# A cross-attention and mixture-of-experts kernel: head reordered, norms on VectorE, gathers of token blocks issued at other tiles

### Which function is being tuned?

```python
def attention(logits, features, Wq, bq, Wk, bk):
    query = einsum('bnc,dc->bnd', features, Wq) + bq
    key = einsum('bnc,dc->bnd', features, Wk) + bk
    prob = softmax(einsum('bnd,bmd->bnm', query, key), axis=-1)
    return einsum('bln,bmn->blm', logits, prob)

def ffn(x):                                  # 1024 tokens
    scores = softmax(x @ gate_w.T)           # 16 experts
    _, indices = top_k(scores, 4)            # 4 of them for each token, weight = score
    for e in range(16):                      # inner width 176
        h = silu(x @ w1[e].T + b1[e]) * (x @ w3[e].T + b3[e])
        y += weight[:, e] * (h @ w2[e].T + b2[e])
    z = silu(x @ sw1.T + sb1) * (x @ sw3.T + sb3) @ sw2.T + sb2   # shared experts, width 352
    return y + z

x = x + attention(layernorm(x), ctx, ...)
x = x + ffn(layernorm(x))
```

### What was edited?

Gathers: 12 instead of 14 ahead of the loop; tile j then issues block j + 12 while that is below 20, and block j + 8 from 20 on, instead of block j + 14 throughout. The waits inside `gather` stay. Both layer norms go from ScalarE (x * rstd + shift) to VectorE ((x - mean) * rstd), and GpSimd no longer computes the shift. All engines work through the head in another order; TensorE does both key products ahead of the query products, and ScalarE runs one Silu on two columns early. No products on zeros are put ahead of TensorE's first data.

```diff
-GATHERS, AHEAD = 8, 14
+GATHERS, EARLY, LATER = 8, 12, 8
+        primer = sb("primer", [P, 2])
@@ GpSimd
                 pool.wait_ge(ready, b + 1)
-                pool.tensor_scalar(minus_mean[:, tiles], moments[:, tiles, 0], -1.0, None, ALU.mult)
-                pool.tensor_scalar(shifted_[:, tiles], moments[:, tiles, 1], EPS, None, ALU.add).then_inc(shift_done, 1)
+                pool.tensor_scalar(shifted[:, tiles], moments[:, tiles, 1], EPS, None, ALU.add).then_inc(shift_done, 1)
                 pool.wait_ge(shift_done, b + 1)
-                pool.tensor_tensor(result_[:, tiles], shifted_[:, tiles], minus_half[:], ALU.pow).then_inc(done, 1)
-                pool.wait_ge(done, b + 1)
-                pool.tensor_tensor(shift_[:, tiles], minus_mean[:, tiles], result_[:, tiles],
-                                   ALU.mult).then_inc(all_done, 1)
+                pool.tensor_tensor(result_[:, tiles], shifted[:, tiles], minus_half[:], ALU.pow).then_inc(done, 1)
...
-            first_std(0)
-            first_std(1)
-            pool.wait_ge(q_done, TH)
-            pool.wait_ge(k_done, TH)
-            pool.memset(weigh_t, 1.0).then_inc(ones_set, 1)
-            first_std(2)
-            first_std(3)
+            for b in range(B):
+                first_std(b)
...
+            second_std(0)
+            second_std(1)
             pool.wait_ge(small_lo, 2)
             split_low_up(0)
-            for b in range(B):
-                second_std(b)
             split_low_up(1)
+            pool.wait_ge(q_done, TH)
+            pool.wait_ge(k_done, TH)
+            pool.memset(weigh_t, 1.0).then_inc(ones_set, 1)
+            second_std(2)
             split_low_up(2)
+            second_std(3)
...
-            for t in range(AHEAD):
+            for t in range(EARLY):
                 gather(t)
             pool.wait_ge(goal_ready, 1)
             def tile(j, slot, par):
-                if j + AHEAD < BLOCKS:
-                    gather(j + AHEAD)
+                if j + EARLY < BRING:
+                    gather(j + EARLY)
+                if BRING <= j + LATER < BLOCKS:
+                    gather(j + LATER)
                 scatter(j, slot)
@@ ScalarE, its head written anew
+            copy_q(0)
+            split_small()
+            copy_q(1)
+            softmax_exp(0)
+            copy_xn(0)
+            softmax_exp(1)
+            copy_prob(0)
...
+            copy_xn2(0)
+            copy_xn2(1)
+            split_up(2)
+            act.wait_ge(consts, 1)
+            act.activation(primer[:], minus_half[:], ACT.Silu)
+            copy_logits(0)
+            gate_step(0, 0)
...
@@ VectorE
+            def normalise(b, src, mom, inv, dst, ready, done):
+                dve.wait_ge(ready, b + 1)
+                for t in (2 * b, 2 * b + 1):
+                    ins = dve.tensor_scalar(dst[:, t, :], src[:, t, :], mom[:, t, 0:1], inv[:, t:t + 1],
+                                            ALU.subtract, ALU.mult)
+                ins.then_inc(done, 1)
...
             copy_k(0)
+            copy_k(1)
             first_moments(0)
             first_moments(1)
-            copy_k(1)
             row_max(0)
             row_max(1)
+            first_norm(0)
+            first_moments(2)
             divide(0)
+            first_norm(1)
+            first_moments(3)
+            divide(1)
             row_max(2)
-            divide(1)
             row_max(3)
-            first_moments(2)
-            first_moments(3)
-            divide(2)
-            divide(3)
+            first_norm(2)
...
             residual(0)
+            divide(2)
+            first_norm(3)
             residual(1)
+            divide(3)
+            second_norm(0)
+            second_norm(1)
             low_part(0)
+            low_part(1)
             residual(2)
-            low_part(1)
             residual(3)
+            second_norm(2)
+            step(0, 0)
+            second_norm(3)
...
@@ TensorE, its head written anew
+            turn_xn(0)
+            turn_prob(0)
+            turn_xn(1)
+            attend(0)
+            turn_prob(1)
+            turn_xn(2)
+            attend(1)
...
+            attend(3)
             gate(0)
+            enter_h1(0)
             gate(1)
+            enter_h3(0)
...
```

More of the change, by code:

```diff
@@ L108, in build @@
         rstd2 = sb("rstd2", [P, TT])
-        shift = sb("shift", [P, TT])
-        shift2 = sb("shift2", [P, TT])
-        minus_mean = sb("minus_mean", [P, TT])
         minus_half = sb("minus_half", [P, 2])
+        primer = sb("primer", [P, 2])
         neg_max = sb("neg_max", [P, TT])
@@ L206, in build @@
         e_raw_in = [sem(f"e_raw_in{n}") for n in range(WRING)]
-        shifted, shifted2 = sem("shifted"), sem("shifted2")
         consts, stat_ready, eps_ready, rstd_ready, stepped = (
@@ L316, in _, with inverse_std @@
             pool.wait_ge(consts, 1)
-            def inverse_std(b, moments, shifted_, result_, shift_, ready, shift_done, done, all_done):
+            def inverse_std(b, moments, shifted, result_, ready, shift_done, done):
                 tiles = slice(2 * b, 2 * b + 2)
                 pool.wait_ge(ready, b + 1)
-                pool.tensor_scalar(minus_mean[:, tiles], moments[:, tiles, 0], -1.0, None, ALU.mult)
-                pool.tensor_scalar(shifted_[:, tiles], moments[:, tiles, 1], EPS, None, ALU.add).then_inc(shift_done, 1)
+                pool.tensor_scalar(shifted[:, tiles], moments[:, tiles, 1], EPS, None, ALU.add).then_inc(shift_done, 1)
                 pool.wait_ge(shift_done, b + 1)
-                pool.tensor_tensor(result_[:, tiles], shifted_[:, tiles], minus_half[:], ALU.pow).then_inc(done, 1)
-                pool.wait_ge(done, b + 1)
-                pool.tensor_tensor(shift_[:, tiles], minus_mean[:, tiles], result_[:, tiles],
-                                   ALU.mult).then_inc(all_done, 1)
+                pool.tensor_tensor(result_[:, tiles], shifted[:, tiles], minus_half[:], ALU.pow).then_inc(done, 1)
             def first_std(b):
-                inverse_std(b, mv, veps, rstd, shift, stat_ready, eps_ready, rstd_ready, shifted)
+                inverse_std(b, mv, veps, rstd, stat_ready, eps_ready, rstd_ready)
             def second_std(b):
-                inverse_std(b, mv2, veps2, rstd2, shift2, stat2_ready, eps2_ready, rstd2_ready, shifted2)
+                inverse_std(b, mv2, veps2, rstd2, stat2_ready, eps2_ready, rstd2_ready)
             def split_low_up(c):
@@ L397, in _, with copy_q @@
             act.wait_ge(ca_in, 16)
-            for n in range(TH):
+            def copy_q(n):
                 act.wait_ge(q_done, n + 1)
@@ L411, in split_up @@
                 act.copy(w_hi[:, c, :], raw[:, c, W1:W2]).then_inc(up_hi, 1)
[L413 to L424, removed]
             def copy_xn(b):
@@ L440, in copy_prob @@
                 act.copy(prob_t[:, b], bank[:, 4 + b, :].rearrange("p (k l) -> p k l", k=2)).then_inc(pt_copied, 1)
[L442 to L459, removed]
             def copy_xn2(b):
@@ L479, in gate_step @@
                                bias=raw[:, i % SC, BIAS:BIAS + 1]).then_inc(silu_ready, 1)
[L481 to L499, removed]
             def high_weights(e):
@@ L506, in high_weights, with copy_goal, exp_weights @@
                 act.copy(split[:, e, 0, :], e_raw[:, e % WRING, :]).then_inc(t_w_hi, 1)
+            def copy_goal():
+                act.wait_ge(goal_turned, 1)
+                act.copy(goal_t[:], bank[0:BLOCKS, PICK, GOAL_T]).then_inc(goal_copied, 1)
+            def exp_weights():
+                act.wait_ge(shift_ready, 1)
+                act.activation(lg_exp[:], lg_exp[:], ACT.Exp)
+                act.activation(weight[:], weight[:], ACT.Exp).then_inc(weight_exp_done, 1)
+            copy_q(0)
[5 more added lines that the diff above has]
+            copy_prob(0)
+            copy_xn(1)
+            softmax_exp(2)
+            copy_prob(1)
+            copy_xn(2)
+            softmax_exp(3)
+            split_up(0)
+            copy_prob(2)
+            copy_xn(3)
+            split_up(1)
+            copy_prob(3)
+            copy_xn2(0)
[5 more added lines that the diff above has]
+            gate_step(0, 0)
+            copy_logits(1)
+            copy_xn2(2)
+            high_weights(0)
+            copy_flipped(0)
+            copy_flipped(1)
+            copy_xn2(3)
+            copy_logits(2)
             gate_step(1, 1)
+            copy_flipped(2)
+            copy_logits(3)
             gate_step(2, 0)
+            copy_flipped(3)
+            high_weights(1)
             gate_step(3, 1)
-            act.wait_ge(goal_turned, 1)
-            act.copy(goal_t[:], bank[0:BLOCKS, PICK, GOAL_T]).then_inc(goal_copied, 1)
-            high_weights(0)
             gate_step(4, 0)
[L515 to L518, removed]
+            copy_goal()
             gate_step(5, 1)
+            exp_weights()
             def copy_x(j, par):
@@ L612, in _, with first_norm, second_norm @@
```

(102 more changed lines are left out.)

### What did one profiled run look like?

The page is one execution under the profiler, slowest core; times in us unless marked ns, Lnnn a source line. Parts: engine busy times, 40 slices in busy tenths (PEclk is TensorE's granted clock), DMA queues, the critical chain, the costliest instruction groups (busy, mean ns, idle before and its releaser), DMA issues.

```text
span 313.4 us, 4130 instructions
## 1 busy us (share of the span) xinstructions
PE 227.0 (72%) x1065; PEld 184.2 (59%) x1065; DVE 130.6 (42%) x394; ACT 95.9 (31%) x246; POOL 96.2 (31%) x122
## 2 busy tenths in 40 slices
PE   4877779998999966335643565346539999999586
PEld 1556557876889955224431444234428999998363
DVE  0873665767688832110111011101135555554075
ACT  1695641033556641011100110011003434343700
POOL 0445320057557220222022201221165344334200
PEclk9999798979999995677567766776578999999879
DMA  7901278214878830111011101110013223210396
GB/s 271 337 0 36 68 176 177 52 50 155 284 245 277 253 112 18 36 50 33 17 34 50 43 9 34 50 47 17 21 67 102 85 86 103 85 53 34 132 347 226
DMA packets 21544, 33.46 MB, mean 107 GB/s; under 512 B 3248, under 2 KB 16568, under 8 KB 21435
## 3 DMA queue, kind: packets, MB, share of 16 engines
q1 hardware_dynamic: 17443, 23.86, 24.7%
q0 software_dynamic: 3792, 8.40, 8.2%
q10 hardware_dynamic: 288, 0.93, 0.8%
HBM read 20.72 MB, written 8.26 MB: 92 GB/s over the span
## 4 chain that ended last, share of the span: by engine, by line
PE 64%; DMA 14%; issue 7%; POOL 5%; DVE 5%; ACT 4%; SPq 1%; POOLq 0%; DVEq 0%
PE bank L1127 19%; PE bank L1148 15%; DMA results<-spare,goal_i 10%; PE bank L968 6%; PE bank L1119 4%; PE bank L1137 4%; PE bank L992 4%; POOL blocks L368 4%; PE bank L1112 3%; DMA arena<-results 3%; PE bank L944 2%; PE bank L1039 1%; ACT arena L416 1%; DMA ca<-const_a 1%; ACT arena L435 1%
## 5 line engine op out<-in xcount | busy, mean ns | idle before, releaser
L368 POOL DMA_INDIRECT blocks<-rows,fetch_i x32 | 31.7, 991 | 123.4 <-PE bank L1112 99.2
L842 DVE COPY spare<-bank 128x256 f32<-128x256 f32 x47 | 19.9, 423 | 116.9 <-DMA results<-spare,goal_i 106.2
L1119 PE MATMUL bank<-btab,spread 128*128 128x352 f32 x47 | 22.3, 475 | 61.8 <-DVE spread L819 61.8
L375 POOL DMA_INDIRECT results<-spare,goal_i x47 | 47.6, 1014 | 43.3 <-DVE spare L842 36.0
L1148 PE MATMUL bank<-arena,spare 88*128 x188 | 57.6, 438 | 0.0
L1127 PE MATMUL bank<-split,xg_hi 128*128 x188 | 54.7, 377 | 2.5 <-issue 0.9
L529 ACT ACTIVATE spare<-bank 128x176 f32<-128x176 f32 x47 | 14.9, 317 | 120.4 <-PE bank L1127 120.3
L1119 PEld LDWEIGHTS bank<-btab,spread 128*128 128x128 f32 x47 | 10.0, 214 | 64.9 <-DVE spread L819 64.9
L1127 PEld LDWEIGHTS bank<-split,xg_hi 128*128 128x128 f32 x188 | 37.8, 222 | 7.4 <-issue 7.4
L1148 PEld LDWEIGHTS bank<-arena,spare 88*128 88x128 f32 x188 | 38.4, 227 | 4.4 <-issue 0.2
L1127 PE MATMUL bank<-split,xg_lo 128*128 x94 | 34.4, 366 | 0.0
(11 more groups left out here) (152 smaller groups left out, 273.6 us busy)
## 6 DMA issues: line engine op xcount, KB each, us to landing
xg<-blocks SPq DMA_DIRECT2D x47, 128.0 KB, 2.0
spare<-w_in SPq DMA_DIRECT2D x16, 352.0 KB, 4.3
arena<-results SPq DMA_DIRECT2D x8, 512.0 KB, 8.1
arena<-w_in SPq DMA_DIRECT2D x1, 2816.0 KB
spare<-wpack SPq DMA_DIRECT2D x3, 385.0 KB, 7.7
blocks<-xr SPq DMA_DIRECT2D x4, 256.0 KB, 6.7
rows<-blocks SPq DMA_DIRECT2D x4, 256.0 KB, 2.2
out_rows<-x SPq DMA_DIRECT2D x8, 128.0 KB, 3.5
```

Source lines behind the costliest of these rows:

```text
L368: pool.indirect_dma_start(out=blocks[:, t % BRING, :], out_offset=None, in_=rows[:, :], in_offset=bass.IndirectOffsetOnAxis(ap=fetch_i[:, ...
L375: pool.indirect_dma_start(out=results[:, :], out_offset=bass.IndirectOffsetOnAxis(ap=goal_i[:, j:j + 1], axis=0), in_=result[:, slot, :], ...
L842: dve.tensor_copy(result[:, slot, :], bank[:, DOWN + par, 0:D]).then_inc(t_result, 1)
L1119: pe.matmul(dst, spread[:, slot, :], btab[:, :], start=True, stop=False)
```

### What were the times without the change?

| | |
|---|---|
| time, median of 3 | 315.06 us |
| the profiled execution: time, span | 315.2 us, 313.4 us |
| TensorE busy | 227.0 us (72%) |
| VectorE busy | 130.6 us (42%) |
| ScalarE busy | 95.9 us (31%) |
| GpSimd busy | 96.2 us (31%) |
| first up products of the expert loop (chain of waits) | from 79.59 us |
| granted TensorE clock 0:10, 30:40, 100:110, 150:200, 250:285 us | 1.00, 0.83, 1.00, 0.67, 1.00 |

### What happened to the run time?

Run time went down by 29.2%.

| | before | after |
|---|---|---|
| time, median | 315.11 us (4 runs, 314.07 to 317.81) | 222.88 us (4 runs, 222.31 to 224.95) |
| the profiled execution: time, span | 315.2 us, 313.4 us | 224.95 us, 222.4 us |
| first up products of the loop | 79.59 us | 81.10 us |
| last up products of the loop | 286.39 us | 193.81 us |

The ratio is 0.7076, 95% interval 0.7011 to 0.7141: 92 us less. The profiled execution is the longest of the four, 2.1 us over their median.

A forecast was written before the change was run, and what follows sets the result against it. The prediction took the expert loop's middle tiles as the largest loss, with GpSimd's gathers waiting for transposes while the result buffers are full. 315.1 - 95 (loop) - 4 (head) = 216 us, range 209 to 223.

The forecast's parts named there:

- The loop: Middle tiles of the expert loop: the 12 waits of gathers for blocks 20 to 31 go, saving 95 us.
- The head: Before the loop: first norms leave ScalarE, where the chain spends 3.9 us; about 4 us saved, uncertain by about as much.
- The end: From the final scatter to the output: not changed, so no term in the sum.

### Why was the prediction right on the loop and wrong on the head?

**The loop: right, in cause and size.** The prediction was that GpSimd, which issues the gather of block j + 14 ahead of the scatter of tile j, has to wait with twelve of these gathers (blocks 20 to 31) for a transpose some ten tiles ahead that the pipeline cannot reach while the result buffers are full, and that with gathers issued 8 tiles ahead it doesn't: 12 x (10.37 - 2.43) = 95 us. This is the main cause of the measured outcome. The loop became 94.1 us shorter, and the old kernel with the new placement alone took 221.2 us, against 222.9 us with the whole change and 315.1 us before. In the kernel's own counts, gather j + 14 waits for the transpose of tile j + 9, nine tiles ahead of the scatter behind it. TensorE reaches that transpose only when the scatter of tile j - 1 has landed and freed its result buffer; only then is the scatter of tile j issued, for which the next gather waits in turn. So each tile paid a round through the pipeline. The mechanism was shown by the distance: with blocks issued 14, 13, 12 and 8 tiles ahead, a round of the pipeline of 8.5 to 10.6 us fell on every tile, every second, every third and none, and 13 and 12 tiles cost 30.1 us and 5.2 us over the 8 of the changed kernel (one run each). The lower clock in the stalled stretch (0.67) took by estimate about 22 of the 94 us; it was rightly in the sum, because both durations were read from rows at the clock that each stretch had.

**The head: the step that failed.** The prediction took 4 us off for the head, since its chain passed through ScalarE's first norms for 3.9 us, which move to VectorE. It measured nothing: the placement alone was 1.7 us faster than the full change, with intervals that overlap, and in the profiled executions the loop started 1.5 us later than before. What the prediction missed is the position of one wait. In the new order TensorE's wait for the split gate and bias tables stands ahead of the first transposes of xn in place of behind attention. GpSimd makes the tables' low parts after the first inverse deviations of all four batches, so TensorE stood idle for 5.3 us, and its clock then fell to a mean of 0.66 for the ten microseconds from 20 us. With that wait behind attention the kernel took 214.0 us, 8.9 us less. With six useless products in the idle time, the wait left in place, it took 219.1 us, 3.7 us less; of these about 0.9 us were four norms of VectorE that took 3.06 in place of 3.93 us, and about 2.8 us, an estimate, the clock. So the wait cost 5.3 us of idle time and 3.7 us behind it, and ate what the norms had brought. The prediction read durations of the operations that moved, and never read what the first instruction behind each moved wait stood for.

That the norms are worth moving was right, but the 4 us were not well founded. With the wait out of the way, norms on ScalarE made the kernel 6.7 us slower than norms on VectorE. Yet the term, which was called uncertain by about as much, is ScalarE's 3.9 us whole, with no number for the norms on VectorE, where they stood in the chain too: first and second norms together for 5.9 us (12 norms) against 6.9 us (14 norms) on ScalarE. The larger part of the 6.7 us came from what stands around the norms, and no run splits it.

**The end: expected unchanged.** In the profiled executions it took 1.6 us more, at a granted clock of 0.81 against 0.86. The profiled execution of the changed kernel was itself 2.1 us over its median, and in the old kernel with the new placement the same part took 26.4 us, so I don't count this as an effect; it was not tried by itself.

**The sum.** Predicted 315.1 - 95 - 4 = 216 us; measured 222.9 us, at the very end of the predicted range of 209 to 223. Of the 6.9 us between them 4 are the gain of the head that did not come, 1.5 the growth of the head and 0.9 the loop, each by the profiled executions; the rest is the end, and what one profiled execution differs from the median. That the time stayed inside the range is owed to its width, not to the head's term.

### What carries over to other kernels?

Where an engine issues two things in order, compare what the first waits for with what the second releases: if the first waits for a step that the second's previous issue lets happen through a ring of few buffers, every issue costs a round of the pipeline. Less lead lets more tiles share a round: 14 tiles of lead cost the old kernel 94 us over 8, and 13 and 12 cost the changed one 30 and 5 us. After reordering a queue, list for each wait the first instruction behind it that needs it; a wait carried along with its block can cost its idle time, and the clock of what follows. And when an operation moves to another engine, count its duration there too, if the chain will pass through that engine.

### What did the runs show of the hardware that was not expected?

A norm on VectorE costs 0.40 us, except in places where GpSimd subtracts beside it. The norms of the changed kernel (min, median, max ns, first and last start us), and GpSimd's subtraction in the same time:

```profile
L599 DVE TENSOR_SCALAR arena<-blocks,mv,rstd x8: 399/402/406, 15.2 to 31.0; 128x256 f32<-128x256 f32 x8
L599 DVE TENSOR_SCALAR blocks<-x,mv,rstd x8: 403/406/2060, 33.8 to 47.0; 128x256 f32<-128x256 f32 x8
```

```profile
34.18 2.54 POOL L331 TENSOR_TENSOR split<-spare,split 128x512 fp32r<-128x512 f32 x2
```

The first norms never take over 406 ns. Among the second norms, of the same shape, one takes 2060 ns; the four that start at 33.76 us take 4.00 us together, while GpSimd subtracts from 34.18 to 36.7 us. The Trainium skill (SBUF — State Buffer, Who interferes with whom) says that a VectorE operation that uses both of its port pairs, as a float32 tensor_scalar in SBUF can, and one of GpSimd lock each other out for a whole instruction. The rows agree in kind. In three other executions, the same four norms beside a subtraction of the same 2.54 to 2.55 us took 3.05 to 3.06 us in the chain, and the longest one 1368 to 1375 ns; in a fourth, they took 3.94 us, with a longest of 2064 ns. So the price varies with how the two meet. No run has these norms without the subtraction beside them, so the cause isn't shown.

Work that serves nothing, in TensorE's idle time, made the kernel 3.7 us faster. It kept TensorE's clock, 1.00 in place of 0.66 from 20 to 30 us, which is by estimate about 2.8 us of it.
